# Three elementwise steps of the recurrent layers on GpSimd, and the factor u inside the matrix that sums a head

## The chip, the core and the metric

The kernel runs on one core of a Trainium2 chip. The metric is the device time of one execution in microseconds (us), as the median of several runs. The engines are called by their usual names: TensorE (PE in the rows, PEld for its weight loads), VectorE (DVE), ScalarE (ACT), GpSimd (POOL) and the DMA queue of SyncE (SP). Each engine takes its own instructions in order, and they wait for each other through semaphores.

## The reference, cut to what matters

Four layers follow each other on `x` of 8 sequences of 112 rows with 512 channels: an attention over a context, two recurrent layers, and a block with two cross attentions and an MLP. The change touches only the recurrent layers. One of them, with `_ln` the layer norm over the channels:

```python
xa = _ln(x, ln1_w, ln1_b)
sx = concatenate([state[:, i0 + 1][:, None], xa[:, :-1]], axis=1) - xa      # the shift
xxx = xa + sx * maa_x
t = tanh(xxx @ maa_w1).reshape(B, L, 5, -1)
m = einsum('blfd,fdc->blfc', t, maa_w2)          # mw, mk, mv, mr, mg
xw = xa + sx * (maa_w + mw)                      # likewise xk, xv, xr, xg
w = exp(-exp(time_decay + tanh(xw @ decay_w1) @ decay_w2))
r, k, v, g = xr @ Wr.T, xk @ Wk.T, xv @ Wv.T, silu(xg @ Wg.T)
def step(s, inp):                                # per head of 16 channels
    a = k_l[..., :, None] * v_l[..., None, :]
    out = einsum('bhs,bhst->bht', r_l, faaaa * a + s)    # faaaa is u
    return a + w_l[..., None] * s, out
y = group_norm(outs) * gn_w + gn_b
x = x + y * g @ Wo.T
xc = _ln(x, ln2_w, ln2_b)
sxc = concatenate([state[:, i0][:, None], xc[:, :-1]], axis=1) - xc         # the shift
rr = sigmoid((xc + sxc * fmaa_r) @ fWr.T)
kk = square(relu((xc + sxc * fmaa_k) @ fWk.T))
x = x + rr * (kk @ fWv.T)                        # the last addition to x
```

## The kernel before

Channels lie on the partitions, in four tiles of 128 (`ct` or `co`, `CT` = 4), rows on the free axis. The eight sequences are two halves of four (`hf`), so a tile of one half is 128x448. All arithmetic is in fp32.

A first stage (the context attention) ends at some 170 us. The recurrent stage runs from there to some 1090 us, and the cross attentions and the MLP fill the rest. The recurrent stage consists of four half layers, (layer 0, half 0), (0, 1), (1, 0), (1, 1). Each has `projections` (norm ln1, shift, the mixing products, the products k, v, r, g), `scans` and `outputs` (product o, norm ln2, shift, the products fk, fr, fv). Half 1 of a layer is computed beside half 0 of the same or the next one, so the scan of one half layer goes beside the outputs and projections of another.

A scan has 32 turns (`TURNS`). In each turn TensorE spreads v (`r_spread`), ScalarE sets the start values (`r_start`), VectorE multiplies by k (`r_kv`, L1775) and makes two scans (`r_scan`, L1784) into one of `NBUF` = 6 buffers, GpSimd multiplies the 128x896 buffer by r (`r_recv`, L1918), and TensorE gathers two buffers at a time (`r_gather`). Scan G waits until buffer G - 6 has been gathered. After eight turns a tile of y is complete.

The steps that the change touches:

- `r_shift` (L1717, VectorE): `sx` = previous row of `xa` minus this row, both in SBUF. It waits for the affine step of ScalarE (`r_aff`, L1415). `r_xxx` (L1735), `r_mixed` (L1742) or `r_ffn` (L1814) on VectorE read it. The norm before it is `r_mean`, `r_cen` (L1704), `r_sq`, `r_var`, `r_std`, `r_inv` (L1682), `r_wide`, `r_normed` (L1712), `r_aff`. There are eight such norms, four tiles each.
- `r_own_value` (L1759, VectorE): `tmp_a` = r times u times k, all in SBUF, when k, r, the decay and the mixing of g are there. `r_own` (L1147, TensorE) multiplies it by `block16`, which sums the 16 channels of a head; `r_own_v` (L1766) multiplies the sum by v, and `r_y` adds the scan's result. The tanh of the next half layer writes `tmp_a` again and so waits for `r_own`.
- `r_fv` (VectorE): `rr` times the product fv (L1821), then `x` += that (L1823), both operands in SBUF. The norm of the next layer (`r_mean`) waits for `x`.

GpSimd does `r_mixx` (L1910: adds `xa` to a mixed tile), `r_recv`, `r_gate` (L1925), and from the end of the scans the low parts of the first late weights (L906).

The order of the recurrent stage is not written out by hand. `recurrent_works` lists every step with its engine, a cost in us and what it comes after, and `ordered` makes one list of them: again and again it takes, of the steps that could begin soonest, the one with the longest path of costs behind it. Each engine then runs its own steps in that order. A cost or an engine that changes can therefore change the order on all engines.

Of the kernel before, what the change touches and what calls it, by code (L numbers as in the profile page):

```python
# [8 lines left out]
ACT = mybir.ActivationFunctionType  # L9
# [178 lines left out]
def recurrent_works():  # L188
# [30 lines left out]
    def norm(tag, x_ready):  # L219
# [15 lines left out]
        return chain([work("DVE", 0.67, "r_shift", tag, ct, after=[aff[ct], state]) for ct in range(CT)])  # L235

    def projections(n):
# [38 lines left out]
        own = chain([work("DVE", 1.1, "r_own_value", *at, ct, after=[k[-1], r[-1], decay[-1], added["g"][-1]]) for ct in range(CT)])  # L276
        summed = chain([work("PE", 0.8, "r_own", *at, ct, after=[own[ct]], bank=True) for ct in range(CT)])
# [37 lines left out]
    def outputs(n, made):  # L315
# [13 lines left out]
        x_set[hf] = chain([work("DVE", 1.6, "r_fv", ("R", *at, "fv"), co, after=rr[-1:], of=fv[co]) for co in range(CT)])  # L329
# [323 lines left out]
def build(nc, xT, ctxT, ctx_tok, s0, shift, weights_in, mix1, mix2, dec1, dec2, cols, rows, consts, out):  # L653
    with ExitStack() as ctx:
# [39 lines left out]
        STATE0 = event("shift_state")  # L694
        TANH, EXPD, DECAY = event("tanh"), event("decay_exp"), event("decay_ready")
# [9 lines left out]
        X_SET = event("x_updated")  # L705
        CEN, INV, NORMED, SX = event("centred"), event("inverse_std"), event("normalised"), event("shifted")
        XXX, MIXED = event("mix_input"), event("mixed")
        ZERO = event("decay_zeroed")
        OWN, OWNV, KV, SCANNED, Y, INVY = event("own"), event("own_value"), event("key_value"), event("scanned"), event("y"), event("y_inverse")
# [9 lines left out]
        GATE = event("y_gated")  # L719

# [10 lines left out]
        with ExitStack() as early:  # L731
# [17 lines left out]
            block16 = sb(early, "block16", [P, P])  # L749
            mean16 = sb(early, "mean16", [P, 32])  # L750
# [85 lines left out]
        def x_source(tag):  # L836

            kind = tag[0]
            if kind == "ln1":
                layer, hf = tag[1:]  # L840
                return ("L0", hf, "o") if layer == 0 else ("R", layer - 1, hf, "fv")
            if kind == "ln2":
                return ("R", tag[1], tag[2], "o")
            if kind == "X":
                _, hf, att = tag
                return ("R", 1, hf, "fv") if att == 0 else ("X", hf, 0, NG - 1, "o")
            return ("X", tag[1], 1, NG - 1, "o")

# [64 lines left out]
        def tensor(e):  # L913
# [41 lines left out]
            def taken_by(tag, co):  # L955
# [6 lines left out]
                if name in ("o", "out"):  # L962
                    return ((X_SET, (tag, co)),)
# [82 lines left out]
            def norm_a(tag):  # L1046
                src = norm_place(tag)[0]
                claim(3, (CEN, (tag, CT - 1)))
                for ct in range(CT):
                    q.wait_ge(*X_SET.at(x_source(tag), ct))  # L1050
# [41 lines left out]
            def r_mean(tag, bank):  # L1092
                claim(bank, (CEN, (tag, CT - 1)))
                for ct in range(CT):
                    q.wait_ge(*X_SET.at(x_source(tag), ct))
# [176 lines left out]
        def barrier_waits(q, place):  # L1272

            if place == "recurrent":
                for co in range(CT):
                    q.wait_ge(*X_SET.at(("L0", 1, "o"), co))
                q.wait_ge(*PICK.at(0))
                q.wait_ge(*EARLY.at("shift"))
            else:
                q.wait_ge(*X_SET.at(("R", 1, 1, "fv"), CT - 1))  # L1280
# [3 lines left out]
        def scalar(e):  # L1284
# [173 lines left out]

            def r_tanh(layer, hf, i, bank):
# [122 lines left out]
            def weigh(group, bb, h):  # L1582
# [6 lines left out]
                if h == HG - 1:  # L1589
# [4 lines left out]
                                            r_state, r_aff, r_hi, r_take, r_tanh, r_tanh2, r_decay, r_start, r_centred, r_stdy, r_gn,  # L1594
# [11 lines left out]
        def vector(e):  # L1606
# [10 lines left out]
            def taken(tag, co):  # L1617
# [3 lines left out]
                if kind == "L0" and name == "o":  # L1621
                    xh = x[:, co, tag[1], :]
                    q.wait_ge(*PROD.at(tag, co))
                    e.scalar_tensor_tensor(xh, src, col("M_alpha"), xh, ALU.mult, ALU.add).then_inc(*X_SET.mark(tag, co))
# [5 lines left out]
                elif name in ("o", "out"):  # L1630
                    xh = x[:, co, tag[1], :]
                    q.wait_ge(*PROD.at(tag, co))
                    if tag[-2] == 0:
                        b = col("M_b2", co) if kind == "M" else col(f"X{tag[2]}_bo", co)
                        e.scalar_tensor_tensor(xh, src, b, xh, ALU.add, ALU.add).then_inc(*X_SET.mark(tag, co))
                    else:
                        e.tensor_tensor(xh, xh, src, ALU.add).then_inc(*X_SET.mark(tag, co))
# [76 lines left out]
            def r_shift(tag, ct):  # L1714
                q.wait_ge(*STATE0.at(tag))
                q.wait_ge(*AFF.at(tag, ct))
                e.tensor_tensor(seq(sx[:, ct, :]), xa_prev[:, ct, :, :], xa_now[:, ct, :, :], ALU.subtract).then_inc(*SX.mark(tag, ct))  # L1717

# [34 lines left out]

            def r_own_value(layer, hf, ct):
                q.wait_ge(*TAKEN.at(("R", layer, hf, "k"), CT - 1))
                q.wait_ge(*TAKEN.at(("R", layer, hf, "r"), CT - 1))
                q.wait_ge(*DECAY.at(layer, hf, CT - 1))
                q.wait_ge(*MIX.at(layer, hf, "g", CT - 1))
                e.scalar_tensor_tensor(tmp_a[:, ct, :], rs[hf][:, ct, :], V(layer, "u", ct), ks[hf][:, ct, :],  # L1759
                                       ALU.mult, ALU.mult).then_inc(*OWN.mark(layer, hf, ct))  # L1760
# [45 lines left out]
            def r_add(tag, co, bank):  # L1806
                xh = x[:, co, tag[2], :]
                q.wait_ge(*PROD.at(tag, co))
                e.tensor_tensor(xh, xh, ps[:, bank, 0:HN], ALU.add).then_inc(*X_SET.mark(tag, co))
# [7 lines left out]
            def r_fv(tag, co, bank):  # L1817
                xh, rr = x[:, co, tag[2], :], ks[tag[2]][:, co, :]
# [3 lines left out]
                q.wait_ge(*KK.at(tag, co))  # L1822
                e.tensor_tensor(xh, xh, rr, ALU.add).then_inc(*X_SET.mark(tag, co))  # L1823
# [57 lines left out]
            def weigh(group, bb, h):  # L1881
# [3 lines left out]
                if h == HG - 1:  # L1885
# [4 lines left out]
                                            r_shift, r_lo, r_xxx, r_mixed, r_vlo, r_own_value, r_own_v, r_kv, r_scan, r_y, r_invy, r_gated, r_add,  # L1890
# [8 lines left out]
        def gpsimd(e):  # L1899
# [11 lines left out]

            def r_recv(G):
# [17 lines left out]
            does = {f.__name__: f for f in (weights, r_mixx, r_recv, r_gate, barrier)}  # L1930
# [7 lines left out]
        def sync(e):  # L1938
# [57 lines left out]
            def ctx_stage():  # L1996
                q.wait_ge(*X_SET.at(("R", 1, 0, "fv"), CT - 1))
# [43 lines left out]
            def linear_by_input(tag):  # L2041
                if tag[0] == "M" and tag[2:] == (NG - 1, "out"):
                    for co in range(CT):
                        q.wait_ge(*X_SET.at(tag, co))
# [119 lines left out]
```

## Time and profile before

| | |
|---|---|
| median of 3 runs | 3244.8 us (3241.21 to 3245.74) |
| the profiled execution | 3238.39 us |
| its span in the trace | 3236.6 us |
| TensorE busy | 2947.6 us (91%) |
| VectorE busy | 1807.4 us (56%) |
| ScalarE busy | 1222.6 us (38%) |
| GpSimd busy | 707.1 us (22%) |
| granted TensorE clock, mean | 0.951 |

The span is the time from the first to the last instruction of the profiled execution; 1.8 us lie around it. The shares are means over stages with different limits, so the rows further down are read by stretch of time. A group of instructions is told by its line in the kernel, its count, the busy time of all and the mean of one. "Idle before" is what the engine waited just ahead of them, with what ended the wait.

### The profile page before, as it was taken

How to read it: one execution, taken by the hardware profiler on the slowest of the kernel's cores; microseconds unless marked ns; L12 is line 12 of the kernel's file. 1: busy time of each engine (PE TensorE's matmuls, PEld its weight loads, DVE VectorE, ACT ScalarE, POOL GpSimd, SP SyncE). 2: the span in 40 equal slices, each digit the busy share in tenths (PEclk: the TensorE clock that was granted, in tenths of full speed). 3: DMA queues.
4: the chain of work that ended last, by engine and by line, in shares of the span. 5: the costliest groups of instructions: out<-in, count | busy, mean ns of one | idle time of the engine just before them, and what ended most of it. 6: DMA issues, size and time to landing. Idle time of an engine off the chain costs nothing.

```text
span 3236.6 us, 37037 instructions
## 1 busy us (share of the span) xinstructions
PE 2947.6 (91%) x14360; PEld 2256.2 (70%) x14360; DVE 1807.4 (56%) x3488; ACT 1222.6 (38%) x2714; POOL 707.1 (22%) x308
## 2 busy tenths in 40 slices
PE   8988988998987899999899999798999998999979
PEld 4533334443443698888798888678888887888868
DVE  1138878588795355555455455445455455546444
ACT  1122322322333344444444344444344344444343
POOL 0025634445543011211111111120211111111101
PEclk9987889998888999999999999899999999999979
DMA  4310011010113000101100101230101110110111
GB/s 185 150 62 27 26 51 39 26 65 15 38 39 117 11 29 27 53 27 40 40 27 27 53 27 40 62 118 14 53 27 40 40 40 14 53 34 33 40 39 64
DMA packets 29630, 154.64 MB, mean 48 GB/s; under 512 B 5312, under 2 KB 10432, under 8 KB 13968
## 3 DMA queue, kind: packets, MB, share of 16 engines
q1 hardware_dynamic: 29456, 152.27, 13.6%
q8 instruction: 115, 1.88, 0.2%
q14 instruction: 59, 0.48, 0.0%
HBM read 150.29 MB, written 1.84 MB: 47 GB/s over the span
## 4 chain that ended last, share of the span: by engine, by line
PE 71%; DVE 14%; ACT 8%; issue 3%; POOL 2%; DMA 2%; SPq 0%; ACTq 0%; DVEq 0%; POOLq 0%
PE ps L995 13%; PE ps L1089 12%; PE ps L1201 5%; PE ps L1203 5%; PE ps L1202 5%; PE ps L1220 4%; PE ps L1218 4%; PE ps L1219 4%; PE ps L1255 3%; PE ps L1008 3%; ACT w_hi L1297 3%; DVE scratch L1871 2%; PE ps L1242 2%; DVE buf L1784 2%; PE ps L1129 2%
## 5 line engine op out<-in xcount | busy, mean ns | idle before, releaser
L906 POOL TENSOR_TENSOR w_lo<-raw,w_hi 128x2048 fp32r<-128x2048 f32 (+1 forms) x80 | 331.7, 4146 | 1873.2 <-ACT w_hi L1297 1873.2
L1218 PE MATMUL ps<-ctx_hi,w_hi 128*128 128x376 f32 x1024 | 349.9, 342 | 3.3 <-DVE q_lo L1628 2.6
L1219 PE MATMUL ps<-ctx_lo,w_hi 128*128 128x376 f32 x1024 | 345.9, 338 | 0.0
L1220 PE MATMUL ps<-ctx_hi,w_lo 128*128 128x376 f32 x1024 | 345.3, 337 | 0.0
L1918 POOL TENSOR_TENSOR buf<-buf,r 128x896 f32<-128x896 f32 x128 | 275.3, 2155 | 274.8 <-DVE buf L1784 224.1
L1201 PE MATMUL ps<-w_hi,ctx_hi 128*128 128x512 f32 (+1 forms) x768 | 308.5, 402 | 8.6 <-DVE ctx_lo L906 4.8
L1202 PE MATMUL ps<-w_lo,ctx_hi 128*128 128x512 f32 (+1 forms) x768 | 304.3, 396 | 0.0
L1203 PE MATMUL ps<-w_hi,ctx_lo 128*128 128x512 f32 (+1 forms) x768 | 303.6, 395 | 0.0
L1568 ACT ACTIVATE scratch<-ps,soft 112x376 f32<-112x376 f32 x256 | 147.1, 574 | 406.4 <-DVE soft L1867 406.3
L1255 PE MATMUL ps<-pt,v_hi 128*128 128x224 f32 (+1 forms) x768 | 221.3, 322 | 63.6 <-DVE pt L906 63.6
L1784 DVE TENSOR_TENSOR_SCAN buf<-w,ps 128x448 f32<-128x448 f32 x256 | 269.5, 1073 | 12.7 <-PE ps L1168 6.8
L906 DVE TENSOR_TENSOR v_lo<-ps,v_hi 128x512 fp32r<-128x512 f32 (+1 forms) x192 | 132.3, 689 | 250.5 <-ACT v_hi L1539 250.5
L1297 ACT ACTIVATE w_hi<-raw 128x2048 fp32r<-128x2048 f32 (+1 forms) x96 | 154.1, 1622 | 215.1 <-PE ps L995 159.8
L1255 PEld LDWEIGHTS ps<-pt,v_hi 128*128 128x128 f32 (+1 forms) x768 | 148.9, 194 | 94.4 <-DVE pt L906 88.8
L1858 DVE SCALAR_TENSOR_TENSOR k_lo<-ps,vec,k_hi 128x375 fp32r<-128x375 f32 x256 | 154.6, 604 | 97.5 <-ACT k_hi L1559 96.6
L1218 PEld LDWEIGHTS ps<-ctx_hi,w_hi 128*128 128x128 f32 x1024 | 195.2, 191 | 5.6 <-DVE q_lo L1628 3.9
L1539 ACT ACTIVATE v_hi<-ps 128x512 fp32r<-128x512 f32 (+1 forms) x192 | 114.3, 595 | 223.5 <-PE ps L1203 223.5
L1219 PEld LDWEIGHTS ps<-ctx_lo,w_hi 128*128 128x128 f32 x1024 | 195.2, 191 | 0.4 <-issue 0.4
L1220 PEld LDWEIGHTS ps<-ctx_hi,w_lo 128*128 128x128 f32 x1024 | 195.0, 190 | 0.0
L1559 ACT ACTIVATE k_hi<-ps,vec 128x375 fp32r<-128x375 f32 x256 | 146.0, 571 | 108.8 <-PE ps L1220 106.8
L906 DVE TENSOR_TENSOR pt<-ps,pt 128x224 fp32r<-128x224 f32 (+1 forms) x512 | 145.5, 326 | 50.4 <-ACT pt L1579 47.4
L1201 PEld LDWEIGHTS ps<-w_hi,ctx_hi 128*128 128x128 f32 (+1 forms) x768 | 143.2, 186 | 41.0 <-issue 6.5
(232 smaller groups left out, 6161.1 us busy)
## 6 DMA issues: line engine op xcount, KB each, us to landing
raw<-weights SPq DMA_DIRECT2D x80, 1024.0 KB, 4.8
plain<-weights SPq DMA_DIRECT2D x40, 1024.0 KB, 4.8
row_raw<-ctxT SPq DMA_DIRECT2D x16, 188.0 KB, 2.4
r<-ctxT SPq DMA_DIRECT2D x3, 752.0 KB, 6.9
k<-ctxT SPq DMA_DIRECT2D x3, 752.0 KB, 9.5
w<-ctxT SPq DMA_DIRECT2D x3, 752.0 KB, 12.3
v<-ctxT SPq DMA_DIRECT2D x3, 752.0 KB, 15.0
x<-xT SPq DMA_DIRECT2D x2, 896.0 KB, 13.7
```

The lines of the kernel that those rows point to most:

```text
L906: return e.tensor_tensor(dst, src, hi.bitcast(F32), ALU.subtract)
L995: m = e.matmul(ps[:, bank, 0:HN], a, b, start=ct == 0 and n == 0, stop=ct == CT - 1 and n == len(pairs) - 1)
L1089: m = e.matmul(ps[:, bank, 0:HN], a, b, start=ct == 0, stop=ct == CT - 1)
L1201: e.matmul(ps[0:n, bank, :], hi, w_hi[s][:, ct, :], start=ct == 0, stop=False)
L1202: e.matmul(ps[0:n, bank, :], hi, w_lo[s][:, ct, :], start=False, stop=False)
L1203: m = e.matmul(ps[0:n, bank, :], lo, w_hi[s][:, ct, :], start=False, stop=ct == CT - 1)
L1218: e.matmul(ps[:, bank, 0:SP], hi, ctx_pair[0][:, bb, ct, :], start=ct == 0, stop=False)
L1219: e.matmul(ps[:, bank, 0:SP], hi, ctx_pair[1][:, bb, ct, :], start=False, stop=False)
L1220: m = e.matmul(ps[:, bank, 0:SP], lo, ctx_pair[0][:, bb, ct, :], start=False, stop=ct == CT - 1)
L1255: m = e.matmul(ps[:, 7, 0:2 * L], v[0][0:n, c, hs], pt[0:n, c, :, :].rearrange("p a b -> p (a b)"), start=c == 0, stop=c == 2)
L1784: m = e.tensor_tensor_scan(bufs[G % NBUF][:, j, :], ws[hf][:, t // PER, :], ps[:, 2 * (G % 2) + j, 0:HN], 0.0, ALU.mult, ALU.add)
L1918: e.tensor_tensor(buf, buf, rs[hf][:, ct, :].unsqueeze(1).broadcast_to([P, 2, HN]), ALU.mult).then_inc(*RECV.mark(G))
```

## The change

- `r_shift` goes from VectorE to GpSimd with the same operands. As the reader `r_mixed` of the old `sx` is now on another engine, it also waits for the last `r_mixed` of g, where the norm before it was an ln1.
- `r_own_value` goes to GpSimd and becomes a plain product r times k. A matrix `own_block` (128x128 for each tile and layer) holds `block16` with each row scaled by u; ScalarE makes it (`r_bonus`, eight times in all), and `r_own` multiplies by it and waits for it.
- The second half of `r_fv`, the addition to `x`, becomes `r_fv_add` on GpSimd. Who waited for `x` after fv waits for that (`x_set`).
- The planner's costs follow: `r_shift` 0.67 on VectorE becomes 1.06 on GpSimd, `r_own_value` 1.1 becomes 1.06 on GpSimd, `r_fv` 1.6 becomes 0.62 on VectorE and 1.06 on GpSimd, and `r_bonus` has 0.3 on ScalarE.

```diff
-        return chain([work("DVE", 0.67, "r_shift", tag, ct, after=[aff[ct], state]) for ct in range(CT)])
+        return chain([work("POOL", 1.06, "r_shift", tag, ct, after=[aff[ct], state]) for ct in range(CT)])
...
-        own = chain([work("DVE", 1.1, "r_own_value", *at, ct, after=[k[-1], r[-1], decay[-1], added["g"][-1]]) for ct in range(CT)])
-        summed = chain([work("PE", 0.8, "r_own", *at, ct, after=[own[ct]], bank=True) for ct in range(CT)])
+        first = hf == 0 and layer
+        weigh = [work("ACT", 0.3, "r_bonus", layer, ct, after=own_done[-1:] if first else []) for ct in range(CT)] if hf == 0 else []
+        own = chain([work("POOL", 1.06, "r_own_value", *at, ct, after=[k[-1], r[-1], decay[-1], added["g"][-1]]) for ct in range(CT)])
+        summed = chain([work("PE", 0.8, "r_own", *at, ct, after=[own[ct], *weigh], bank=True) for ct in range(CT)])
...
-        x_set[hf] = chain([work("DVE", 1.6, "r_fv", ("R", *at, "fv"), co, after=rr[-1:], of=fv[co]) for co in range(CT)])
+        gated = chain([work("DVE", 0.62, "r_fv", ("R", *at, "fv"), co, after=rr[-1:], of=fv[co]) for co in range(CT)])
+        x_set[hf] = chain([work("POOL", 1.06, "r_fv_add", ("R", *at, "fv"), co, after=[gated[co]]) for co in range(CT)])
...
             def r_own(layer, hf, ct, bank):
                 q.wait_ge(*OWN.at(layer, hf, ct))
+                q.wait_ge(*BONUS.at(layer, ct))
                 claim(bank, (OWNV, (layer, hf, ct)))
-                e.matmul(ps[:, bank, 0:HN], block16[:, :], tmp_a[:, ct, :], start=True, stop=True).then_inc(*OWNP.mark(layer, hf, ct))
+                e.matmul(ps[:, bank, 0:HN], own_block[:, ct, :], tmp_a[:, ct, :], start=True, stop=True).then_inc(*OWNP.mark(layer, hf, ct))
...
+            def r_bonus(layer, ct):
+                if layer:
+                    q.wait_ge(*OWNP.at(layer - 1, NH - 1, CT - 1))
+                e.activation(own_block[:, ct, :], block16[:, :], ACT.Copy, scale=V(layer, "u", ct)).then_inc(*BONUS.mark(layer, ct))
...
             def r_fv(tag, co, bank):
-                xh, rr = x[:, co, tag[2], :], ks[tag[2]][:, co, :]
+                rr = ks[tag[2]][:, co, :]
                 q.wait_ge(*RR.at((*tag[:3], "fr"), CT - 1))
                 q.wait_ge(*PROD.at(tag, co))
                 e.tensor_tensor(rr, rr, ps[:, bank, 0:HN], ALU.mult).then_inc(*KK.mark(tag, co))
-                q.wait_ge(*KK.at(tag, co))
-                e.tensor_tensor(xh, xh, rr, ALU.add).then_inc(*X_SET.mark(tag, co))
...
+            def r_shift(tag, ct):
+                n = NORM_ORDER.index(tag)
+                q.wait_ge(*STATE0.at(tag))
+                q.wait_ge(*AFF.at(tag, ct))
+                if n and NORM_ORDER[n - 1][0] == "ln1":
+                    q.wait_ge(*MIXED.at(*NORM_ORDER[n - 1][1:], "g", CT - 1))
+                e.tensor_tensor(seq(sx[:, ct, :]), xa_prev[:, ct, :, :], xa_now[:, ct, :, :], ALU.subtract).then_inc(*SX.mark(tag, ct))
+
+            def r_own_value(layer, hf, ct):
+                q.wait_ge(*TAKEN.at(("R", layer, hf, "k"), CT - 1))
+                q.wait_ge(*TAKEN.at(("R", layer, hf, "r"), CT - 1))
+                q.wait_ge(*DECAY.at(layer, hf, CT - 1))
+                q.wait_ge(*MIX.at(layer, hf, "g", CT - 1))
+                e.tensor_tensor(tmp_a[:, ct, :], rs[hf][:, ct, :], ks[hf][:, ct, :], ALU.mult).then_inc(*OWN.mark(layer, hf, ct))
+
+            def r_fv_add(tag, co):
+                xh = x[:, co, tag[2], :]
+                q.wait_ge(*KK.at(tag, co))
+                e.tensor_tensor(xh, xh, ks[tag[2]][:, co, :], ALU.add).then_inc(*X_SET_P.mark(tag, co))
```

## Rows read from the trace of the kernel before

**Rows 1.** The page: span, and busy time of each engine.

```profile
span 3236.6 us, 37037 instructions
PE 2947.6 (91%) x14360; PEld 2256.2 (70%) x14360; DVE 1807.4 (56%) x3488; ACT 1222.6 (38%) x2714; POOL 707.1 (22%) x308
```

**Rows 2.** Busy time: recurrent stage, and a piece without normalisation.

```profile
core 0: us, PE busy (x) PEld busy (x) DVE busy (x) ACT busy (x) POOL busy (x), PEclk, DMA share, GB/s
170.00:1090.00 920.00, 803.50 (x2805) 370.32 (x2804) 676.45 (x789) 263.71 (x513) 388.76 (x227) 0.88 0.12 41
585.00:660.00 75.00, 73.78 (x202) 31.87 (x201) 38.03 (x49) 21.55 (x42) 19.11 (x17) 0.94 0.09 28
```

**Rows 3.** VectorE groups, 170 to 1090 us: count, busy us, mean ns, idle.

```profile
L1784 DVE TENSOR_TENSOR_SCAN buf<-w,ps 128x448 f32<-128x448 f32 x256 | 269.5, 1073 | 12.7 <-PE ps L1168 6.8 <-ACT w L1476 2.7 <-issue 1.4
L1717 DVE TENSOR_TENSOR sx<-xa 128x448 f32<-128x448 f32 x32 | 32.0, 1000 | 0.9 <-ACT xa L1415 0.9
L1759 DVE SCALAR_TENSOR_TENSOR tmp_a<-r,vec,k 128x448 f32<-128x448 f32 x16 | 26.1, 1638 | 4.7 <-ACT r L1441 4.7
L1823 DVE TENSOR_TENSOR x<-x,k 128x448 f32<-128x448 f32 x16 | 13.9, 868 | 0.5
L1814 DVE SCALAR_TENSOR_TENSOR r<-sx,vec,xa 128x448 f32<-128x448 f32 x16 | 14.7, 932 | 0.0
```

**Rows 4.** The moved lines alone: shortest, median, longest ns; first, last start.

```profile
L1717 DVE TENSOR_TENSOR sx<-xa x32: 594/618/4377, 172.5 to 1037.2; 128x448 f32<-128x448 f32 x32
L1759 DVE SCALAR_TENSOR_TENSOR tmp_a<-r,vec,k x16: 650/1752/2604, 268.7 to 886.3; 128x448 f32<-128x448 f32 x16
L1823 DVE TENSOR_TENSOR x<-x,k x16: 624/626/2110, 521.0 to 1078.4; 128x448 f32<-128x448 f32 x16
```

**Rows 5.** Eight stretches where VectorE is full: the sum (columns as above).

```profile
sum 340.00, PE 280.58 PEld 131.54 DVE 322.42 ACT 95.93 POOL 162.46; mean PE 35.07 PEld 16.44 DVE 40.30 ACT 11.99 POOL 20.31
```

**Rows 6.** The same eight stretches, of L1717, L1759 and L1823 alone: the sums.

```profile
sum 340.00, DVE 21.31; mean DVE 2.66
sum 340.00, DVE 8.27; mean DVE 1.03
sum 340.00, DVE 8.89; mean DVE 1.11
```

**Rows 7.** Six pieces, a normalisation beside the scan: the last, and the sum.

```profile
920.00:940.00 20.00, 9.31 (x26) 3.01 (x26) 20.00 (x23) 3.65 (x8) 9.34 (x4) 0.53 0.02 9
sum 180.00, PE 126.17 PEld 55.87 DVE 173.81 ACT 57.21 POOL 83.74; mean PE 21.03 PEld 9.31 DVE 28.97 ACT 9.53 POOL 13.96
```

**Rows 8.** In order of time: start us, us, engine ... [idle before <-releaser].

```profile
434.65 7.44 DVE L1759 SCALAR_TENSOR_TENSOR tmp_a<-r,vec,k 128x448 f32<-128x448 f32 x3 [2.67 <-ACT r L1441]
442.77 4.94 PE L1089 MATMUL ps<-tmp_b,plain 128*128 128x448 f32 x8 [2.31 <-DVE x L1809]
450.96 3.17 PE L1089 MATMUL ps<-tmp_b,plain 128*128 128x448 f32 x8
...
671.34 14.19 POOL L1918 TENSOR_TENSOR buf<-buf,r 128x896 f32<-128x896 f32 x6 [13.84 <-ACT r L1441]
...
1030.36 4.50 POOL L906 TENSOR_TENSOR w_lo<-raw,w_hi 128x2048 fp32r<-128x2048 f32 x1 [7.38 <-ACT w_hi L1297]
1030.97 4.38 DVE L1717 TENSOR_TENSOR sx<-xa 128x448 f32<-128x448 f32 x1 [0.56 <-ACT xa L1415]
1038.83 14.86 PE L1089 MATMUL ps<-k,plain 128*128 128x448 f32 x32 [11.80 <-DVE k L1814]
```

**Rows 9.** Groups of GpSimd in 170 to 1090 us.

```profile
L1918 POOL TENSOR_TENSOR buf<-buf,r 128x896 f32<-128x896 f32 x128 | 275.3, 2155 | 274.8 <-DVE buf L1784 224.1 <-ACT r L1441 50.5
L1910 POOL TENSOR_TENSOR g<-g,xa 128x448 f32<-128x448 f32 x32 | 33.7, 1054 | 49.8 <-DVE g L1742 49.8
```

**Rows 10.** Two ScalarE groups of copies, 170 to 1090 us.

```profile
L1433 ACT ACTIVATE k<-ps 128x448 f32<-128x448 f32 x16 | 8.7, 544 | 73.9 <-PE ps L1089 73.9
L1484 ACT ACTIVATE ps<-s_t 128x8 f32<-128x8 f32 x128 | 22.4, 175 | 175.1 <-PE ps L1157 174.2
```

More of the change, by code:

```diff
@@ L694, in build @@
         STATE0 = event("shift_state")
+        BONUS = event("bonus_ready")
         TANH, EXPD, DECAY = event("tanh"), event("decay_exp"), event("decay_ready")
@@ L704, in build @@
         MAX0, NEG0, INV0, PROB0, CTXV = event("max0"), event("neg_max0"), event("inverse0"), event("prob0"), event("context0")
-        X_SET = event("x_updated")
-        CEN, INV, NORMED, SX = event("centred"), event("inverse_std"), event("normalised"), event("shifted")
+        X_SET_D = event("x_updated")
+        CEN, INV, NORMED = event("centred"), event("inverse_std"), event("normalised")
         XXX, MIXED = event("mix_input"), event("mixed")
         ZERO = event("decay_zeroed")
-        OWN, OWNV, KV, SCANNED, Y, INVY = event("own"), event("own_value"), event("key_value"), event("scanned"), event("y"), event("y_inverse")
+        OWNV, KV, SCANNED, Y, INVY = event("own_value"), event("key_value"), event("scanned"), event("y"), event("y_inverse")
         GATED = event("y_scaled")
@@ L719, in build @@
         GATE = event("y_gated")
+        SX, OWN, X_SET_P = event("shifted"), event("own"), event("x_updated_last")
         x = sb(ctx, "x", [P, CT, NH, HN])
@@ L749, in build @@
             block16 = sb(early, "block16", [P, P])
+            own_block = sb(early, "own_block", [P, CT, P])
             mean16 = sb(early, "mean16", [P, 32])
@@ L847, in x_source, with x_set @@
             return ("X", tag[1], 1, NG - 1, "o")
+        def x_set(tag, co):
+            return (X_SET_P if tag[-1] == "fv" else X_SET_D).at(tag, co)
         def rows_free(q, tag):
@@ L962, in taken_by @@
                 if name in ("o", "out"):
-                    return ((X_SET, (tag, co)),)
+                    return ((X_SET_D, (tag, co)),)
                 if kind == "R" and name == "v":
@@ L1593, in scalar @@
             does = {f.__name__: f for f in (weights, linear, linear_by_input, score0, turn0, norm_a, norm_m, norm_b, norm_c, barrier, r_sq, r_std,
-                                            r_state, r_aff, r_hi, r_take, r_tanh, r_tanh2, r_decay, r_start, r_centred, r_stdy, r_gn,
+                                            r_state, r_aff, r_hi, r_take, r_bonus, r_tanh, r_tanh2, r_decay, r_start, r_centred, r_stdy, r_gn,
                                             split_ctx, ctx_next, bias_rows, bias_slots, value, key, score, turn, weigh)}
@@ L1752, in r_vlo @@
                 m.then_inc(*LO.mark(tag, co))
[L1754 to L1760, printed above, removed]
             def r_own_v(layer, hf, ct, bank):
@@ L1889, in vector @@
             does = {f.__name__: f for f in (weights, linear, linear_by_input, score0, weigh0, norm_a, norm_b, norm_c, barrier, r_cen, r_inv, r_normed,
-                                            r_shift, r_lo, r_xxx, r_mixed, r_vlo, r_own_value, r_own_v, r_kv, r_scan, r_y, r_invy, r_gated, r_add,
+                                            r_lo, r_xxx, r_mixed, r_vlo, r_own_v, r_kv, r_scan, r_y, r_invy, r_gated, r_add,
                                             r_ffn, r_fv, split_ctx, ctx_next, bias_rows, bias_slots, value, key, score, turn, weigh)}
@@ L1928, in barrier @@
                 barrier_waits(q, place)
-            does = {f.__name__: f for f in (weights, r_mixx, r_recv, r_gate, barrier)}
+            does = {f.__name__: f for f in (weights, r_mixx, r_shift, r_own_value, r_fv_add, r_recv, r_gate, barrier)}
             q.wait_ge(*FIRST.at("ones"))
@@ L1996, in ctx_stage @@
             def ctx_stage():
-                q.wait_ge(*X_SET.at(("R", 1, 0, "fv"), CT - 1))
+                q.wait_ge(*x_set(("R", 1, 0, "fv"), CT - 1))
                 for bb in range(HB):
```

22 lines of the change are left out of this document (9 added, 13 removed).

## The prediction, made before the changed kernel ran

> **What bounds the kernel now.** The page comes first: TensorE is busy for 91% of the span and VectorE for 56% [rows 1]. That mean hides the stage that is changed, so the busy times by stretch come next. From 170 to 1090 us, in which all moved instructions lie [rows 4], TensorE is busy for 803.5 of 920 us, VectorE for 676.5, GpSimd for 388.8 and ScalarE for 263.7, at a mean granted clock of 0.88 [rows 2]. Neither large engine fills the stage; they take turns. Where no normalisation runs beside the scan, TensorE is full: 73.8 of 75 us, with VectorE at half [rows 2]. In eight stretches of together 340 us VectorE is full instead (322.4 us), and TensorE, with 280.6 us, has holes [rows 5]. Six pieces of these, 180 us, each have a norm chain in between the turns of a scan: VectorE 173.8 us, TensorE 126.2 us; in the last of them TensorE works for 9.3 of 20 us at a granted clock of 0.53, near the lower of its two levels [rows 7]. So what an instruction on VectorE costs is read from the 340 us, and hardly anything from the rest.
>
> Last the groups of VectorE, because their means show what they wait for. The shift (L1717) has a median of 618 ns but a mean of 1000; L1759 shortest 650, mean 1638; L1823 median 626, mean 868 [rows 3, 4]. All three read both inputs from SBUF. The scan, with one input in PSUM, stays at 1073 ns [rows 3]. The reason is seen at 1030 us: a shift that began 0.6 us after a GpSimd operation of 4.50 us took 4.38 us [rows 8]. A VectorE instruction with two SBUF inputs stands still while GpSimd works. The Trainium skill says the same (SBUF — State Buffer, "Who interferes with whom"): the second one to start is blocked until the first is through. What hangs on it here is that the rule speaks against putting more on GpSimd as well: L1735 and L1814 stay on VectorE with two SBUF inputs.
>
> **What leaves VectorE.** 32 shifts, 16 own values and 16 additions: 32.0 + 26.1 + 13.9 = 72.0 us [rows 3]. Without GpSimd in the way they would be 32 x 0.618 + 16 x 0.650 + 16 x 0.626 = 40.2 us, so 31.8 us of it is blocking [rows 4]. In the 340 us in which VectorE is full lie 21.3 + 8.3 + 8.9 = 38.5 us [rows 6]; I take this as the gross gain. Two more places count although VectorE isn't full there. At 434.65 three own values take 7.44 us, an addition to x queued behind them comes late, and TensorE stands for 2.31 us and then runs the next product in 4.94 us instead of 3.17, while the tail of the scan beside it waits as well [rows 8]: 3 us. And the remaining own values, beside the burst of 14.19 us that GpSimd has from 671.34 on [rows 8]: 2 us. The gross is 43.5 us. Part of it is saved while TensorE is full too: the additions and half of the own values, 8.9 + 4.1 of the 38.5 us. These come back only in so far as the scan then ends earlier; I take about half, minus 6 us.
>
> **What comes onto GpSimd.** 64 instructions of 128x448 with two inputs. The nearest row is L1910, the same size, at 1.054 us [rows 9]; it is nearly the same operation, so I take it: 67.5 us, and GpSimd goes from 388.8 to 456 us of the stage, half of it. It has room: ahead of `r_recv` it waits 224.1 us for the scan [rows 9]. What counts is the delay within the chains. Four shifts go beside ScalarE's affine steps, and only the last one shows: 1.05 - 0.62 us longer, a hop to another engine (I take 0.1), and, because `r_recv` of 2.155 us [rows 9] is under way half of the time, 0.5 us on the mean. That is 1.0 us for each of seven norms (the first has no scan beside it and hardly counts): 7 us. The last addition of each fv, with the next norm behind it, costs the same: 4 us. The own values come as r is ready, when GpSimd has a backlog of up to six `r_recv` (14.19 us at 671 [rows 8]). They lengthen this backlog by up to 4.2 us, and the six buffers hold the scan up by some of it; or they come behind it, and y and the next tanh, some turns away, don't mind. I take 1 us for each half layer: 4 us; the bounds are 0 and 16.8 us. L1735 and L1814 (excess over 0.65 us now 16 x 0.28 = 4.5 us for one of the three groups [rows 3]) will meet the shift of the next tile as well as `r_recv`: I leave them where they are, with bounds of 5 us less and 10 us more.
>
> GpSimd's queue is in order. A shift that waits for its affine step holds up the `r_recv` behind it, and through the ring of six buffers the scan; a ring of six turns covers 13 us by its scans alone (six times 2 x 1.07 [rows 3]), far above a wait of one affine step. The new wait for the last `r_mixed` of g is over long before the next norm. If the cover were gone, each norm would cost the turn a 2.155 us step again.
>
> **The small parts.** `r_bonus` is eight ScalarE copies of 128x128. Its price isn't in the trace: above the 175 ns of a 128x8 copy, below that of a 128x448 copy [rows 10]; 0.3 us each, 2.4 us in all, on an engine that is idle for 656 of the 920 us [rows 2]. It is hidden by that; uncovered it would cost at most four copies of 128x448, 2.2 us, in each of the two layers. `r_own` has the same shape as before, with another matrix loaded: nothing. No DMA is moved, and SP's queue stays as it is.
>
> At the end of the stage, from 1027 us, no scan runs. There TensorE waits 11.80 us for the ffn inputs, 3.8 us of it (4.38 - 0.62) because of the weight split on GpSimd [rows 8]. After the change the shift may stand behind that same 4.50 us operation in GpSimd's queue, or before it. I put 0 here, bounds of 4 us each way.
>
> **The sum.** 43.5 - 6 - 7 - 4 - 4 = 22.5 us less, rounded to 22. On the profiled execution that gives 3238.4 - 22 = 3216.4 us; its time is 6.4 us below the median, so the median after is 3244.8 - 22 = 3222.8 us.
>
> One rule of the skill would turn the sum: GPSIMD Engine Reference, "4.1 Engine selection", sends elementwise work with two inputs to VectorE, as GpSimd takes about twice as long. The ratio is here too, 1.054 against 0.618 us. If all 64 excesses of 0.44 us lay on the path, 28 us in place of the 7 + 4 us above, the gain would be 5 us, near the second rival; as most of them lie beside other work, I don't follow it.
>
> **The rivals.**
>
> *More comes back (10%).* TensorE's holes close, its clock stays up, and the blocking is gone also in L1814. All 72.0 us leave, less 15 us of delays, which is 57 us; as they can't all lie on the path I give it 50 us: 3195 us. For it: products take 4.94 instead of 3.17 us after a hole [rows 8], clock 0.53 [rows 7]. Against it: outside the 340 us TensorE is full.
>
> *Nothing is seen (16%).* Only the shifts in the starved pieces were on the path (21.3 us [rows 6]), 15 us of delays and some 4 us of the planner's new order eat that: 3243 us. For it: the stage's stretches without a norm are bound by TensorE [rows 2], and the work of TensorE doesn't change.
>
> *Slower, GpSimd's queue (14%).* The planner lets the `r_recv` of a backlog go first, since the whole rest of the scan hangs on each. Then the last shift stands behind two of them, 4.3 us in each of seven norms (30 us), the last fv addition likewise (17 us), and once the shifts wait out the burst at 671 us (14 us): 61 us of delays against 37.5 us gross, 23 us slower: 3268 us. It decides against the change from 3.4 us per chain on (37.5 us over 11 chains), that is one and a half `r_recv`. Against it: behind a norm hang the outputs, the next projections and their scan, a path that is about as long as that of a later turn, and `r_recv` waits for the scan more often than not (224.1 us [rows 9]), so it comes singly, except in the burst after r.
>
> That the change doesn't do what it says can be left out: the operations and their engines are written in the diff.
>
> **How the numbers follow.** Forecast 60% (gain of 8 to 40 us), more 10%, nothing 16%, slower 14%. What a measurement of this kernel can tell from no change is about 0.2%, 6.5 us. Faster by more: 60 + 10 + 2 from the edge of the second case = 72%; within: 14%; slower: 14%. The range leaves out the top of the first rival and most of the third: 3197 to 3254 us, which also holds the bounds of the unknown costs (16.8 - 4, 10 and 4 us above, 5 + 4 + 4 below).
>
> **What would show it.** VectorE busy in the stage down from 676.5 to about 604 us, GpSimd up to about 456; the shift on GpSimd at 1.05 us; the six starved pieces shorter, with TensorE busy for more than 70% of each; the time after 1090 us the same. Wrong would be the forecast if the shift's readers wait for GpSimd for more than 3 us in each norm, if `r_recv` is seen ahead of shifts that are ready, if L1814 gets much longer, or if the stage gets no shorter though VectorE has lost its 72 us.

## The result, and the profile after

| | before | after |
|---|---|---|
| median | 3245.18 us (4 runs, 3241.21 to 3245.74) | 3223.22 us (4 runs, 3219.80 to 3224.72) |
| profiled execution, its span | 3238.39, 3236.6 us | 3224.38, 3222.6 us |
| last addition to x ends | 1079.0 us | 1061.8 us |
| from there to the end | 2157.6 us | 2160.8 us |

The ratio is 0.9937 (95% interval 0.9925 to 0.9949): 22.0 us by the medians, 20 us by the ratio, where 22 us were forecast. The two profiled executions are only 14.0 us apart; the stage itself lost 17.2 us and the stretch behind it grew by 3.2 us, with the same instructions. No run ties that to the stage: over the 14 traces of this case the stretch behind it takes 2156.6 to 2164.7 us, and the two longest (2163.7 and 2164.7 us) stand behind stages that were longer than before (the shifts doubled, and the hop of 0.16 us in the kernel before, both below). In this stretch TensorE is busy for 1999.6 us before and 2004.2 after, at a granted clock of 0.974 (the highest of the 14) and 0.971, and VectorE for 1114.3 and 1114.6 us. The profiled execution of before, at 3238.39 us, is also 6.8 us under the median of its kernel. So the 3.2 us lie within what executions differ by, and no cost of the change can be read from them.

The page of the kernel after, the rows that answer to [rows 1], and its busy time by stretch, in the column order of [rows 2]:

```profile
span 3222.6 us, 37049 instructions
PE 2945.5 (91%) x14360; PEld 2259.4 (70%) x14360; DVE 1756.5 (55%) x3424; ACT 1223.8 (38%) x2720; POOL 770.7 (24%) x372
...
170.00:1090.00 920.00, 813.29 (x2894) 384.63 (x2895) 631.42 (x735) 267.19 (x524) 452.19 (x291) 0.90 0.12 41
```

VectorE has lost 50.9 us in the whole span (1807.4 to 1756.5), not 72, and GpSimd has gained 63.6 us (707.1 to 770.7), of the 67.5 forecast. Most of what is missing of VectorE's 72 us is in its groups, which answer to [rows 3] (count, busy us, mean ns, idle before); L1817 is the former L1814, L1746 the former L1735:

```profile
L1817 DVE SCALAR_TENSOR_TENSOR k<-sx,vec,xa 128x448 f32<-128x448 f32 x16 | 23.2, 1464 | 0.3 <-POOL sx L1919 0.3
L1746 DVE SCALAR_TENSOR_TENSOR tmp_b<-sx,vec,xa 128x448 f32<-128x448 f32 x16 | 17.9, 1131 | 0.3 <-POOL sx L1919 0.3
L1817 DVE SCALAR_TENSOR_TENSOR r<-sx,vec,xa 128x448 f32<-128x448 f32 x16 | 15.7, 996 | 0.0
```

The same before, for the two that [rows 3] doesn't have:

```profile
L1814 DVE SCALAR_TENSOR_TENSOR k<-sx,vec,xa 128x448 f32<-128x448 f32 x16 | 14.1, 882 | 0.1
L1735 DVE SCALAR_TENSOR_TENSOR tmp_b<-sx,vec,xa 128x448 f32<-128x448 f32 x16 | 12.4, 775 | 0.1
```

The readers of the shift have grown. With output r the group had 14.7 us before [rows 3]; together the three have 41.2 us before and 56.8 us after. 15.6 us of what VectorE was spared came back as blocking in three groups that nobody touched. The rest is in the counting: records of VectorE that follow each other overlap a little, and the page counts such time once. The groups of the stage, each record in full, sum up to 706.2 us before and 649.2 after, 57.0 us less, which is the 72 less the 15.6 to within 1 us. The main groups of GpSimd, which answer to [rows 9]:

```profile
L1939 POOL TENSOR_TENSOR buf<-buf,r 128x896 f32<-128x896 f32 x128 | 270.4, 2114 | 183.0 <-DVE buf L1787 140.4 <-ACT r L1452 42.5
L1919 POOL TENSOR_TENSOR sx<-xa 128x448 f32<-128x448 f32 x32 | 33.7, 1066 | 189.7 <-ACT xa L1426 189.7
L1926 POOL TENSOR_TENSOR tmp_a<-r,k 128x448 f32<-128x448 f32 x16 | 18.9, 1181 | 0.0
L1931 POOL TENSOR_TENSOR x<-x,k 128x448 f32<-128x448 f32 x16 | 18.1, 1133 | 38.1 <-DVE k L1824 38.1
```

Its idle time ahead of `r_recv` (L1939) fell from 274.8 to 183.0 us; the new work, 70.7 us of it, lies in those gaps. How GpSimd and VectorE block each other after the change is seen at the norm ln2 of (0, 1), in order of time. The planner has put one `r_recv` between any two shifts of this norm:

```profile
661.22 2.11 POOL L1939 TENSOR_TENSOR buf<-buf,r 128x896 f32<-128x896 f32 x1
663.28 1.32 POOL L1919 TENSOR_TENSOR sx<-xa 128x448 f32<-128x448 f32 x1
664.56 2.09 POOL L1939 TENSOR_TENSOR buf<-buf,r 128x896 f32<-128x896 f32 x1
666.61 1.31 POOL L1919 TENSOR_TENSOR sx<-xa 128x448 f32<-128x448 f32 x1
...
662.33 1.47 DVE L1817 SCALAR_TENSOR_TENSOR k<-sx,vec,xa 128x448 f32<-128x448 f32 x1
665.25 1.88 DVE L1817 SCALAR_TENSOR_TENSOR k<-sx,vec,xa 128x448 f32<-128x448 f32 x1
```

The reader that starts at 665.25, in the middle of the `r_recv` of 664.56, takes 1.88 us where the shortest of its group takes 0.65; the shift behind that `r_recv` starts at 666.61 and takes 1.31 us where the median is 0.94. At the end of the stage the blocking only changed its place. Before, the shift itself stood still beside the weight split of 4.50 us [rows 8]; now its reader does:

```profile
1011.89 4.37 POOL L1919 TENSOR_TENSOR sx<-xa 128x448 f32<-128x448 f32 x4 [7.64 <-ACT xa L1426]
1016.22 4.87 POOL L916 TENSOR_TENSOR w_lo<-raw,w_hi 128x2048 fp32r<-128x2048 f32 x1
...
1012.86 8.72 DVE L1817 SCALAR_TENSOR_TENSOR k<-sx,vec,xa 128x448 f32<-128x448 f32 x4 [0.32 <-POOL sx L1919]
```

And what TensorE waited for it, from the list of waits (us in total, times, longest):

```profile
PE ps L1099 <- DVE k L1817: 11.5, 1, 11.5
```

The four readers take 8.72 us in all, against four times 0.65 unblocked, and TensorE waits 11.5 us for them, against 11.80 us before [rows 8].

### The profile page after: what moved, and what is told of

It is laid out like the page before. It is cut to its first block, busy times and chain, and to the rows that moved or that the text cites. A ratio compares the mean times of both kernels' runs of the same rounds, so it can differ in the third digit from the quotient of the medians.

```text
span 3222.6 us, 37049 instructions
## 1 busy us (share of the span) xinstructions
PE 2945.5 (91%) x14360; PEld 2259.4 (70%) x14360; DVE 1756.5 (55%) x3424; ACT 1223.8 (38%) x2720; POOL 770.7 (24%) x372
## 3 DMA queue, kind: packets, MB, share of 16 engines
q8 instruction: 115, 1.88, 0.2%
## 4 chain that ended last, share of the span: by engine, by line
PE 72%; DVE 14%; ACT 8%; issue 3%; DMA 2%; POOL 2%; SPq 0%; ACTq 0%; DVEq 0%; POOLq 0%
PE ps L1005 13%; PE ps L1099 12%; PE ps L1212 5%; PE ps L1214 5%; PE ps L1213 5%; PE ps L1231 4%; PE ps L1229 4%; PE ps L1230 4%; PE ps L1266 3%; PE ps L1018 3%; ACT w_hi L1308 3%; DVE scratch L1872 2%; DVE buf L1787 2%; PE ps L1253 2%; PE ps L1139 2%
## 5 line engine op out<-in xcount | busy, mean ns | idle before, releaser
L1939 POOL TENSOR_TENSOR buf<-buf,r 128x896 f32<-128x896 f32 x128 | 270.4, 2114 | 183.0 <-DVE buf L1787 140.4
## 6 DMA issues: line engine op xcount, KB each, us to landing
k<-ctxT SPq DMA_DIRECT2D x3, 752.0 KB, 10.6
w<-ctxT SPq DMA_DIRECT2D x3, 752.0 KB, 13.1
```

The source lines that it names most:

```text
L1939: e.tensor_tensor(buf, buf, rs[hf][:, ct, :].unsqueeze(1).broadcast_to([P, 2, HN]), ALU.mult).then_inc(*RECV.mark(G))
```

## The experiments

My theory was that of the forecast: VectorE is full in some 340 us of the stage, an instruction taken from it there is time saved, and GpSimd gives part of it back by delays and blocking. Rival A: the reordered list makes the gain, not the engine. Rival B: the own values alone make it, as they were blocked most. Later came the question how much any result here hangs on the list's order. All ratios are to the kernel before, on the same chip; microseconds are the ratio's share of 3243 us.

**One move at a time.** In each, the other two steps are back on VectorE, in the code and in the planner. The own value stays the plain product r times k, and `r_bonus` with the scaled matrix stays too. The edit for the first, without the functions, which change their engine's block (the others are alike):

```diff
-        own = chain([work("POOL", 1.06, "r_own_value", ...) for ct in range(CT)])
+        own = chain([work("DVE", 1.1, "r_own_value", ...) for ct in range(CT)])
...
-        x_set[hf] = chain([work("POOL", 1.06, "r_fv_add", ...) for co in range(CT)])
+        x_set[hf] = chain([work("DVE", 0.98, "r_fv_add", ...) for co in range(CT)])
...
-            does = {... (weights, r_mixx, r_shift, r_own_value, r_fv_add, r_recv, r_gate, barrier)}      # gpsimd
+            does = {... (weights, r_mixx, r_shift, r_recv, r_gate, barrier)}
-            does = {... r_normed, r_lo, ...}                                                              # vector
+            does = {... r_normed, r_own_value, r_fv_add, r_lo, ...}
```

The shift alone:

> Only the shift goes to GpSimd; the product r times k (by the scaled matrix) and the last addition to x are on VectorE again, in the planner too. My theory (the gain comes from VectorE's full stretches, in which 21.3 of the 38.5 us were shifts; 7 us of delay): 14 us faster than before, 3231 us. Rival A (the reordered list brings the gain, not the engine): near the changed kernel or near before, without relation to 14. Rival B (the gain is that of the own values, whose blocking was the largest): within 4 us of before.

Measured: 1.0001 (0.9991 to 1.0010), no gain at all. The own values alone:

> Only r times k goes to GpSimd, with u in the matrix. My theory: 8.3 us in full stretches and 5 us at 434 and 671 us, less 4 us of backlog and 2 us where TensorE is full: 7 us faster than before, 3238 us. Rival B (the blocked own values, 26.1 us with 15.7 us of blocking, are what the change gains by): 15 us or more faster, 3230 us or less.

Measured: 0.9960 (0.9945 to 0.9975), 13 us. The addition alone:

> Only the last addition to x goes to GpSimd. My theory: 8.9 us in full stretches, of which half counts, less 4 us of delay in the chain to the next norm: 0 to 2 us faster, 3243 to 3245 us. If the chain x, norm, product is what matters there, it is slower by up to 4 us.

Measured: 0.9952 (0.9935 to 0.9968), 16 us. None of the three is what my breakdown says (14, 7 and 2 us), and their sum, 29 us, isn't the 20 us of the whole either. Each of them has a list of its own, though. Rival B fits the first two and not the third, where the own values stayed on VectorE and 16 us were gained all the same.

**The new list with the old engines.** The planner is that of the changed kernel, VectorE does the three steps (the own value as the plain product):

```diff
-            does = {... (weights, r_mixx, r_shift, r_own_value, r_fv_add, r_recv, r_gate, barrier)}      # gpsimd
+            does = {... (weights, r_mixx, r_recv, r_gate, barrier)}
-            does = {... r_normed, r_lo, ...}                                                              # vector
+            does = {... r_normed, r_shift, r_own_value, r_fv_add, r_lo, ...}
```

> The list of steps is that of the changed kernel, but VectorE does all three steps, as before (own value as a plain product with the scaled matrix). My theory: without the relief of VectorE the order has nothing to give, 0 to 8 us slower than before: 3245 to 3253 us. Rival A (the new order makes the gain): 10 to 20 us faster than before, 3225 to 3235 us.

Measured: 0.9995 (0.9986 to 1.0005). Rival A falls in its plain form: the new list alone brings 2 us or nothing. With the list held fixed, the engine is worth 0.9937 / 0.9995 = 0.9942, some 19 us (14 to 24 by the two intervals). In this list the three steps take 56.4 us of VectorE (26.2, 20.4 and 9.8), and the readers of the shift grow from 43.7 to 56.8 us when the steps leave. The starts of the mean of each later norm, read from the traces (us), show where:

| norm | before | new list, old engines | after |
|---|---|---|---|
| ln2 (0, 0) | 448 | 437 | 438 |
| ln1 (1, 0) | 534 | 526 | 525 |
| ln2 (0, 1) | 656 | 648 | 643 |
| ln1 (1, 1) | 741 | 744 | 735 |
| ln2 (1, 0) | 902 | 886 | 874 |
| ln of the late stage | 996 | 987 | 967 |
| ln2 (1, 1) | 1018 | 1020 | 1000 |

The first 10 us are the list's, and VectorE with all its work doesn't keep them; the 20 us between the last two columns build up from the third row to the sixth.

**The converse: the new engines, planned as before.** The planner has the engines and costs of before (own value and shift 1.1 and 0.67 on VectorE, `r_fv` as 0.62 and 0.98), GpSimd does the three steps. Its list isn't quite that of before, as `r_bonus` and the split of `r_fv` are in it: by the planner in the two kernel files, 65 of TensorE's 519 steps stand in another order, against 228 in the list of the changed kernel. The edit:

```diff
-        return chain([work("POOL", 1.06, "r_shift", ...) for ct in range(CT)])
+        return chain([work("DVE", 0.67, "r_shift", ...) for ct in range(CT)])
...
-        own = chain([work("POOL", 1.06, "r_own_value", ...) for ct in range(CT)])
+        own = chain([work("DVE", 1.1, "r_own_value", ...) for ct in range(CT)])
...
-        x_set[hf] = chain([work("POOL", 1.06, "r_fv_add", ...) for co in range(CT)])
+        x_set[hf] = chain([work("DVE", 0.98, "r_fv_add", ...) for co in range(CT)])
```

> The three steps on GpSimd, but the planner still thinks them on VectorE with the costs of before, so that the list is nearly that of before. If the gain comes from the engines alone: 3222 to 3228 us. If GpSimd's queue needs the planner to place them (a step planned elsewhere makes r_recv wait or waits behind it): 3230 us up to more than before.

Measured: 0.9981 (0.9971 to 0.9991), 6 us. With this list, which doesn't know where the steps run, two thirds of the gain are missing. A wait appears that the changed kernel has only for 0.3 us:

```profile
DVE k L1817 <- POOL sx L1919: 13.2, 7, 5.5
```

**The shift alone in this same list.** The planner and its list are exactly those of the last one; in the code own value and addition are back on VectorE.

> Only the shift is on GpSimd, and the planner still thinks it on VectorE with its old cost, so that the list is that of before but for small steps. Doubling the shifts cost 16 us, so taking them off VectorE should be worth about as much. If my term for what GpSimd adds (7 us for the last tile of seven norms) holds: 9 us faster than before, 3231 us. If the readers of the shift are blocked by the next tile's shift and by r_recv, or wait for a shift that the old list puts behind an r_recv: within 4 us of before, with L1817 and L1746 at over 1.0 us on the mean in the trace and VectorE waiting for GpSimd's shifts.

Measured: 0.9959 (0.9947 to 0.9971), 13 us. The same move that brought nothing in the list of its own planner brings 13 us in another. Its reader with output k in the trace, by its group with the wait for GpSimd's shift behind the last bar:

```profile
L1817 DVE SCALAR_TENSOR_TENSOR k<-sx,vec,xa 128x448 f32<-128x448 f32 x16 | 16.9, 1067 | 10.6 <-POOL sx L1931 10.6
```

So the waiting that I named as a sign of a failure is there (10.6 us), and the gain as well. The blocking is there in part: 1067 ns here, but L1746 is at 946 ns, and the three readers together take 46.5 us, 5.3 more than before. Beside it the converse above says what the other two moves add in that list: nothing. By the ratios they cost 7 us (0.9959 against 0.9981), by the traces 1.4 us of the stage: the last addition to x ends at 1070.1 us with all three and at 1068.7 us with the shift alone. No run shows why.

**How much is the order worth by itself?** One number of the planner, its allowance for a hop between engines, in the kernel before and in the changed one:

```diff
-    hop = 0.12
+    hop = 0.16
```

> The kernel before with the planner's allowance for a hop between engines raised from 0.12 to 0.16 us; no instruction changes, only the order of some. If the order by itself is worth little: within 3 us of before. If lists that differ by chance differ by 5 us or more, the single moves (0, 10 and 15 us measured) can't be told from their orders.

Measured: 1.0014 (1.0004 to 1.0024), 4.5 us slower.

> The same change of the hop in the changed kernel. If the order is worth little: within 3 us of the changed kernel, 3220 to 3226 us. Else the gain of 22 us holds some luck of the order, and this one may be anywhere from 3215 to 3240 us.

Measured: 0.9896 (0.9879 to 0.9913), median 3204.60 us (3202.11 to 3208.98), 34 us faster than before and 13 us faster than the changed kernel. It beats both, with no instruction changed; its page:

```profile
span 3200.4 us, 37053 instructions
PE 2937.9 (92%) x14360; PEld 2256.2 (70%) x14360; DVE 1756.1 (55%) x3424; ACT 1228.2 (38%) x2723; POOL 771.5 (24%) x372
```

Busy times are those of the changed kernel to within 8 us; its norms start at 517, 631, 711, 852 and 948 us where the table above has 525, 643, 735, 874 and 967. Two samples aren't a distribution, but a change of 0.04 us in one allowance moved the kernel by 4 and by 13 us. In TensorE's list it put 139 and 175 of 519 steps in another order. What a single move brings, in a list made for it, can't be known here to better than that. The fairest reading of the same hop in both: at 0.16 us the three moves bring 0.9896 / 1.0014 = 0.9882, 38 us, where they bring 20 us at 0.12.

The planner itself had part of this on paper. It adds up a time for each step; the end of the last addition to x in its list, worked out from the kernel files, stands here beside the measured one (us, counted from different starts, so only differences compare):

| kernel | planner | trace |
|---|---|---|
| before | 880.8 | 1079.0 |
| after | 864.3 | 1061.8 |
| before, hop 0.16 | 881.6 | 1082.4 |
| after, hop 0.16 | 848.5 | 1039.8 |
| shift alone | 891.2 | 1077.1 |
| own values alone | 874.6 | 1069.0 |
| addition alone | 876.3 | 1068.8 |
| own values and addition (below) | 874.8 | 1068.3 |

It has the change at 16.5 us (measured 17.2) and the hop after it at another 15.8 us (measured 22.0). The list of the shift alone it has 10.4 us later than before, where the trace has 1.9 us earlier. So that the shift alone brought nothing fits a gain of some 12 us which a poor list took back, near the 13 us in the other list; this is a fit of figures and no experiment.

**Without the shift.** The changed kernel with the shift back on VectorE, code and planner:

```diff
-        return chain([work("POOL", 1.06, "r_shift", ...) for ct in range(CT)])
+        return chain([work("DVE", 0.67, "r_shift", ...) for ct in range(CT)])
```

> The changed kernel with the shift back on VectorE, in the planner too. If the shift brings nothing on GpSimd because its readers L1817 and L1746 are then blocked by it and the norm chain gets longer, and the other two add up (10 + 15 us): 3217 to 3222 us, not slower than the changed kernel. If the shift does bring some 14 us in company, as my prediction has it: 3235 us or more.

Measured: 0.9963 (0.9951 to 0.9975), 12 us, 8 us less than the whole. It lies between the two expectations; with an uncertainty of the order of 10 us it decides nothing.

**Doubling each step, in the unchanged list.** This leaves the planner alone, and its list is the same step by step: the kernel before, where VectorE computes each of the steps once more, into a tile `spare` that nobody reads, ahead of the real one. The edit for the shift:

```diff
             def r_shift(tag, ct):
                 q.wait_ge(*STATE0.at(tag))
                 q.wait_ge(*AFF.at(tag, ct))
+                if SPARE.count:
+                    q.wait_ge(SPARE.sem, SPARE.count)
+                e.tensor_tensor(seq(spare[:, :]), xa_prev[:, ct, :, :], xa_now[:, ct, :, :], ALU.subtract).then_inc(*SPARE.mark("again", SPARE.count))
                 e.tensor_tensor(seq(sx[:, ct, :]), xa_prev[:, ct, :, :], xa_now[:, ct, :, :], ALU.subtract).then_inc(*SX.mark(tag, ct))
```

> The kernel before, in its own order, where VectorE computes every shift a second time into a spare tile, just ahead of the real one. It adds some 32 us of VectorE time where the shifts are. By my prediction's gross (21.3 of 32.0 us lie where VectorE is full and count wholly): 20 to 25 us slower than before. If VectorE's time at the shifts is worth little, as the shift alone brought nothing on GpSimd: under 8 us slower.

Measured: 1.0050 (1.0030 to 1.0070), 16 us slower. The own values and the additions likewise, each with the operands and the place of the real one:

> The same for the own values r times u times k: a second one into a spare tile ahead of each, 10 us unblocked, up to 26 us blocked. By my gross (8.3 + 5 of 26.1 us): 8 to 13 us slower. If the own values are worth what the move alone brought (10 us or more for 26.1 us): 10 us or more for 26; if the place is free: under 4 us.

Measured: 1.0040 (1.0030 to 1.0051), 13 us slower.

> The same for the last addition to x: a second one into a spare tile ahead of each, 10 to 14 us of VectorE time. By my gross (half of 8.9 us): 3 to 6 us slower. If the addition is worth the 15 us that its move alone brought: 10 to 15 us slower. If that gain was luck of the order: under 6 us.

Measured: 1.0009 (1.0000 to 1.0019), 3 us slower. The groups of the three kernels, for each the spare instruction and the real one:

```profile
L1721 DVE TENSOR_TENSOR spare<-xa 128x448 f32<-128x448 f32 x32 | 32.4, 1013 | 0.4 <-issue 0.4
L1722 DVE TENSOR_TENSOR sx<-xa 128x448 f32<-128x448 f32 x32 | 23.4, 732 | 0.0
```

```profile
L1763 DVE SCALAR_TENSOR_TENSOR spare<-r,vec,k 128x448 f32<-128x448 f32 x16 | 24.3, 1519 | 4.7 <-ACT r L1443 4.7
L1765 DVE SCALAR_TENSOR_TENSOR tmp_a<-r,vec,k 128x448 f32<-128x448 f32 x16 | 24.4, 1524 | 0.0
```

```profile
L1827 DVE TENSOR_TENSOR spare<-x,k 128x448 f32<-128x448 f32 x16 | 14.6, 910 | 0.5
L1828 DVE TENSOR_TENSOR x<-x,k 128x448 f32<-128x448 f32 x16 | 9.9, 616 | 0.0
```

Against [rows 3] VectorE has 32.4 + 23.4 - 32.0 = 23.8 us more for the shifts, 24.3 + 24.4 - 26.1 = 22.6 us for the own values and 14.6 + 9.9 - 13.9 = 10.6 us for the additions. A microsecond of VectorE is thus worth 16.2 / 23.8 = 0.68, 13.0 / 22.6 = 0.57 and 2.9 / 10.6 = 0.28 us at the three places. For the 32.0, 26.1 and 13.9 us that the change takes away this gives 21.8, 15.0 and 3.8 us, 40.6 us in all. The intervals of the ratios are wide: 9.7 to 22.7 us, 9.7 to 16.5 us and 0 to 6.2 us slower, which makes 13 to 31, 11 to 19 and 0 to 8 us of the three products. The own values depend on the counting too: their doubling made other blocked groups shorter, and the page has only 17.5 us more of VectorE in the whole span, which would give 0.74 and 19 us.

## Why the prediction was right, and how well its steps stand

*What bounds the stage.* Right, as far as the intervals reach. A microsecond of VectorE is worth 0.68, 0.57 and 0.28 us at the three places. The forecast had the shifts at 21.3 / 32.0 = 0.67, the own values, with the two extra places and less half of 4.1 us, at 11.3 / 26.1 = 0.43, and the additions, halved because TensorE is full there too, at 4.4 / 13.9 = 0.32 [rows 3, 6].

*The gross gain.* Forecast 21.3 for the shifts, 8.3 + 5 for the own values, 8.9 for the additions, less 6 us where TensorE is full too: 37.5 us. The doubling gives 40.6 us, by place 21.8, 15.0 and 3.8 us. With the intervals above the sum may be some 10 us more or less, and adding time is not quite the mirror of taking it away; within that the terms stand, and the additions are worth less per microsecond than the shifts, as forecast. Whether the 3 and 2 us of the two extra places are there no run shows.

*What GpSimd gives back.* Forecast 7 + 4 + 4 = 15 us. By 40.6 less the measured 20 it is some 20 us, as open as the 40.6. The step that failed is the term for L1735 and L1814: I put it at nothing, with bounds of 5 us less and 10 us more, and they grew by 15.6 us. The lower bound came from one of three groups; all three had 10.2 us above 0.65 us each. If a microsecond at these readers is worth 0.68 us, as at the shifts beside them, the 15.6 us cost 11 us; that is an estimate, and no run takes this blocking away by itself. The rule of the Trainium skill that I quoted (SBUF — State Buffer, "Who interferes with whom") named it, and the trace of after agrees, with L1817 at 1464 ns where it had 882. With 11 us for them some 9 us are left for the three delays that I had at 15; none of the three was measured by itself. So at least one term was too small and others were too large or the gross too small, and that the sum still came out at 22 is in part luck. For the shift, 21.8 against 13 us in the list planned as before leaves 8 to 9 us for delay and blocking together, in a list that differs from that of before.

*The planner.* This is what the prediction lacked. It put 4 us of reordering into one rival, where a change of 0.04 us in one allowance moved the kernel by 4 us before and 13 us after the change. That the forecast hit within 2 us is therefore partly luck: with the other allowance in both kernels the same change gives 38 us. That the engines make the 20 us is shown in the new list (19 us with it held fixed, and the list alone 2 us or nothing), and that VectorE's time is what counts is shown by the doubling. In the list planned as before the same engines bring only 6 us, and why is open beyond the 13.2 us of waits. How the gain splits over the three moves isn't shown, as the single moves (0, 13, 16 us) ride on lists of their own. Rival B falls: the addition alone brings 16 us and the shift, in the list planned as before, 13 us, both with the own values on VectorE.

*The rivals.* "More comes back" needs no blocking on L1814; there was more of it, and the 34 us of the other list came with as much blocking (L1817 with output k at 1602 ns). "Slower, GpSimd's queue" didn't come: the planner put shifts and own values between the `r_recv` of the backlog, one by one. With a list planned as before VectorE waits 13.2 us for shifts.

*The small parts.* `r_bonus` takes what was estimated, and hides; the tail came out at nothing, as forecast:

```profile
L1473 ACT ACTIVATE own_block<-block,vec 128x128 f32<-128x128 f32 x8 | 2.6, 388 | 4.7 <-PE ps L1158 4.7
```

Its 2.6 us are near the 2.4 forecast. From the mean of the last norm to the last addition it is 61 us before and after.

*The signs.* GpSimd at 452 us in the stage (forecast 456) was right, but by two misses that met: the new work took 70.7 us where I had 67.5, and `r_recv` 4.9 us less than before. The shift on GpSimd is at 1.066 us on the mean, 0.937 in the median (forecast 1.05). VectorE at 631.4 us was wrong (604): 15.6 us are the blocking, 5.7 us are late stage, of which 28 us lie in that window now and 11 us before (13.1 and 7.4 us of VectorE), and most of the rest is the overlap of records. L1814 getting much longer was named as a sign of a wrong forecast; it came, at 1464 ns for 882, and the gain came beside it. The full stretches did get shorter (pieces of 20 us with VectorE at 17.5 or more: 340 us before, 300 after), but TensorE's share in them stayed the same, 83%, and two starved pieces still have it at 10.2 and 11.4 of 20 us; I expected over 70% in each. The gain came as fewer starved pieces, not as better filled ones. The time after the stage was to stay the same and grew by 3 us in the profiled execution, which lies within its spread over the 14 traces.

## What to carry to other kernels

Price an instruction by doubling it in place, in the order that is there: three short edits gave the value of VectorE's time at three places, if roughly, where moving the steps one by one gave numbers that didn't add up. Before believing in a few microseconds from a change that a planner reorders, move one harmless constant of the planner, and read the end that the planner itself computes for each list: here the constant was worth up to 13 us, over half of the change, it made the fastest kernel, and the planner's own figure pointed that way. And when work goes from VectorE to GpSimd, give a price to the VectorE instructions with two SBUF inputs that stay: they are the ones that stood still here.

## What the runs showed of the hardware

GpSimd's time for a 128x448 fp32 operation with two inputs isn't one number: the medians in the changed kernel are 937 ns for the shift, 1051 to 1054 for the addition of `xa`, 1132 for the addition to x and 1135 for the product r times k, where I took 1.054 us for all. And the blocking works both ways: `r_recv` takes 2.44 us instead of 2.09 where it starts during a VectorE instruction with two SBUF inputs, as here at 460.96, while the reader of the shift that comes next, at 462.38, takes 1.51 us:

```profile
460.96 2.44 POOL L1939 TENSOR_TENSOR buf<-buf,r 128x896 f32<-128x896 f32 x1 [0.28 <-DVE buf L1787]
...
460.81 0.65 DVE L1817 SCALAR_TENSOR_TENSOR k<-sx,vec,xa 128x448 f32<-128x448 f32 x1
462.38 1.51 DVE L1817 SCALAR_TENSOR_TENSOR k<-sx,vec,xa 128x448 f32<-128x448 f32 x1
```
